# A DRAM-to-DRAM copy moved to another place in SyncE's order, behind the second half's scores

## The diff under test

SyncE's list of a step goes from copy, load, transpose to load, transpose, copy. The copy of group t waits for both halves of group t's first scores (`s_psum`), in place of the transposed maximum of group t-1 (`maxT_psum`).

```diff
             def copy_x(t):
 
                 wait(sp, copied, 16 * t)
-                wait(sp, maxT_psum, t)
+                wait(sp, s_psum, DC * (t + 1))
                 nc.sync.dma_start(out.rearrange("(g b) n d -> g (b n) d", b=G)[t],
                                   x.rearrange("(g b) n d -> g (b n) d", b=G)[t]).then_inc(copied, 16)
...
-            ORDER = ("C0 X0 T0").split()
+            ORDER = ("X0 T0 C0").split()
             FIRST = ("T0 X0 C0").split()
             LAST = ("D0+ D1+").split()
```

## The computation

```python
h = jnp.maximum(_layernorm(x, axis=-1), 0.0)
x = x + _L0_gnn_ref(h, adj, adj, L0_gnn_b)      # one max over features for each node
h = jnp.maximum(_layernorm(x, axis=-1), 0.0)
x = x + _L1_gnn_ref(h, ...)                     # 8 heads of masked attention, projection,
return x                                        # then o + layernorm(o)

# inside _L1_gnn_ref
attn = jnp.einsum('bhnd,bhmd->bhnm', q, k) * scale
attn = jnp.where(attn_mask[None, None] == 0, -jnp.inf, attn)
attn = jax.nn.softmax(attn, axis=-1)
o = jnp.einsum('bhnm,bhmd->bhnd', attn, v).transpose(0, 2, 1, 3).reshape(b, n, d)
o = o @ w_proj + b_proj
```

## Where the time went without the edit

| | |
|---|---|
| median of 2 runs | 790.28 us (785.23 to 795.33) |
| profiled execution, its own time | 777.74 us |
| its span | 775.7 us |
| TensorE busy | 715.5 us (92%) |
| VectorE busy | 613.9 us (79%) |
| ScalarE busy | 506.3 us (65%) |
| GpSimd busy | 399.5 us (51%) |
| chain of waits | PE 88%, issue 4%, DVE 3%, DMA 2% |
| DMA | 70.49 MB, mean 91 GB/s |

### Profiler output for the unedited kernel

One profiled execution on the slowest core, in us unless ns is written; L12 is line 12 of the kernel. 1 busy time (PEld: TensorE's weight loads), 2 busy tenths in 40 slices (PEclk: granted clock), 3 DMA queues, 4 the chain that ended last, 5 costly groups with the idle time before them and its releaser, 6 DMA issues.

```text
span 775.7 us, 37342 instructions
## 1 busy us (share of the span) xinstructions
PE 715.5 (92%) x16133; PEld 489.9 (63%) x16133; DVE 613.9 (79%) x1482; ACT 506.3 (65%) x1159; POOL 399.5 (51%) x723
## 2 busy tenths in 40 slices
PE   6799999999998999899989998999999998899972
PEld 2366766667665666666556675666777665666651
DVE  3658888888787898787677887898888967777746
ACT  4366787777666777656766676777776666665551
POOL 5325555565454556455444654556555644544336
PEclk9899999999999999999999999999999999999995
DMA  7332455444444554434534354554444445342222
GB/s 186 108 86 71 98 112 112 103 94 87 100 92 86 112 103 95 81 89 80 112 83 85 85 110 85 112 108 88 95 99 92 105 84 105 62 79 36 30 30 55
DMA packets 102819, 70.49 MB, mean 91 GB/s; under 512 B 68368, under 2 KB 101904, under 8 KB 102160
## 3 DMA queue, kind: packets, MB, share of 16 engines
q1 hardware_dynamic: 86288, 51.85, 26.6%
q0 software_dynamic: 16368, 16.25, 16.0%
HBM read 34.54 MB, written 33.03 MB: 87 GB/s over the span
## 4 chain that ended last, share of the span: by engine, by line
PE 88%; issue 4%; DVE 3%; DMA 2%; ACT 1%; POOL 1%; SPq 1%; DVEq 0%; POOLq 0%; ACTq 0%
PE a_ps L346 22%; PE sum_ps L468 11%; PE a_ps L358 11%; PE pv_ps L438 8%; PE sum_ps L441 7%; PE sc_ps L417 7%; PE sc_ps L389 7%; PE sc_ps L367 6%; PE a_ps L328 5%; PE pv_ps L453 2%; PE sc_ps L421 2%; DMA x_sb<-in_x 1%; DVE smax L692 1%; DMA out<-y_sb 1%; ACT p_sb L572 1%
## 5 line engine op out<-in xcount | busy, mean ns | idle before, releaser
L572 ACT ACTIVATE p_sb<-sc_ps 128x512 f32<-128x512 f32 x256 | 142.7, 602 | 58.6 <-PE sc_ps L421 58.6
L692 DVE TENSOR_REDUCE smax<-sc_ps 128x4 f32<-128x512 f32 x256 | 158.5, 681 | 7.4 <-PE sc_ps L389 7.3
L872 POOL TENSOR_TENSOR oT_lo<-oT,oT_hi 128x256 f16<-128x256 f32 x128 | 84.8, 674 | 121.7 <-ACT oT_hi L585 121.7
L346 PE MATMUL a_ps<-hT,w_hi 128*128 128x512 f16 x512 | 135.4, 388 | 6.7 <-DVE qk_lo L680 3.6
L680 DVE TENSOR_TENSOR qk_lo<-a_ps,qk_hi 128x512 f16<-128x512 f32 x128 | 86.3, 674 | 24.3 <-ACT qk_hi L559 22.5
L438 PE MATMUL pv_ps<-p_sb,v_sb 128*32 128x128 f32 x2048 | 105.1, 276 | 0.4 <-DVE oT L725 0.4
L441 PE MATMUL sum_ps<-p_sb,sel_sum 128*32 128x128 f32 x2048 | 104.2, 273 | 0.0
L866 POOL TENSOR_TENSOR h_parts<-h_sb,h_parts 128x256 f16<-128x256 f32 x128 | 84.5, 678 | 31.0 <-ACT h_parts L535 29.2
L725 DVE TENSOR_TENSOR oT<-pv_ps,pv_sb 128x512 f32<-128x512 f32 x64 | 44.3, 692 | 62.8 <-PE pv_ps L453 62.8
L565 ACT ACTIVATE cpart<-sc_ps,max_flag 128x128 f16<-128x128 f32 x32 | 11.8, 367 | 115.4 <-PE sc_ps L395 115.4
L527 ACT ACTIVATE h_sb<-x_sb,shift,rstd 128x256 f32<-128x256 f32 x128 | 78.3, 614 | 7.0 <-POOL shift L859 7.0
(11 more groups left out here) (112 smaller groups left out, 1782.8 us busy)
## 6 DMA issues: line engine op xcount, KB each, us to landing
x_sb<-in_x SPq DMA_DIRECT2D x32, 512.0 KB, 4.0
out<-in_x SPq DMA_DIRECT2D x31, 512.0 KB, 3.7
out<-y_sb POOLq DMA_DIRECT2D x31, 512.0 KB, 6.0
w_sb<-in_L_gnn_w_qkv SPq DMA_DIRECT2D x1, 768.0 KB, 7.0
hT<-h_parts SPq DMA_TRANSPOSE x33, 4.6
out<-y_sb SPq DMA_DIRECT2D x2, 256.0 KB, 2.1
wp_sb<-in_L_gnn_w_proj SPq DMA_DIRECT2D x1, 256.0 KB, 5.3
gamma_sb<-in_L_gnn_ln_gamma SPq DMA_DIRECT2D x1, 128.0 KB, 5.6
```

The lines of the kernel that those rows point to most:

```text
L346: mm = nc.tensor.matmul(a_ps[c % 2][:].rearrange("p (b n) -> p b n", b=G), w[:, dc, col:col + P], hT[:, par, part, :, dc], start=(k == 0), ...
L572: nc.scalar.activation(p_sb[:, j, i], sc_ps[i][:], ACT.Exp, scale=SCALE).then_inc(p_ready, 1)
L692: nc.vector.tensor_reduce(smax[:, i, 0, j], sc_ps[i][:], AX.X, ALU.max).then_inc(smax_ready, 1)
L872: nc.gpsimd.tensor_tensor(oT_lo[:, b], oT[:, b], oT_hi[:, b], ALU.subtract).then_inc(olo_ready, 1)
```

## On the chip

New time over old: 0.9623, so faster.

| | before | after |
|---|---|---|
| median | 789.68 us (776.04 to 795.33, 10 runs) | 753.27 us (751.35 to 756.9, 11 runs) |
| profiled execution, its own time | 777.74 us | 753.27 us |
| its span | 775.7 us | 751.4 us |
| TensorE busy | 715.5 us (92%) | 709.4 us (94%) |
| "issue" in the chain of waits | 4% | 2% |

The ratio is 0.9623, 95% interval 0.958 to 0.9665: faster. The instruction lists of all engines but SyncE are the same, and so are the DMA packets (102,819, 70.49 MB); only the copy's place among SyncE's issues differs.

The account below looks back on a forecast made before the run. The prediction took TensorE, busy 92% of the span, as the bound: 777.74 us less 33 us gives 745 us if all long steps become short; counting on most, it expected 758 us, between 742 and 798.

Parts of the forecast that it names:

- The long steps hold late instruction fetches: TensorE's first scores and transposed scores: "issue" pieces of 1.55 and 0.74 us in long steps are late instruction fetches over DMA.
- The copy holds the fetch, and 3.5 us of room are enough: Copy issued some 3.5 us earlier lands at about 417.3, not 420.7 us; a fetch queued behind it should arrive in time.
- If all long steps become short, 33 us go; most of them should: Whole span: 11 of 29 step distances above 24 us exceed 21.5 us by about 33 us together; most should become short.
- The floor: Whole kernel with all long steps short: the profiled 777.74 us loses 33 us and becomes 745 us.
- The second stall: The 0.74 us "issue" piece inside the first scores of a long step, also taken for a late instruction fetch.
- the 2.7 us of a long step: Stall per long step, which the strongest case against the change puts into nearly every step, 30 x 2.7 us.
- The strongest rival: At the copy's new place: the fetch stalls nearly every step by 2.7 us, 826 us in all; slower was given 0.15.
- The other rival: In SyncE's step: the store's issue, not the copy, causes the stalls, so nothing changes; within 2% was given 0.29.

## Review

### Why the prediction was right

**Main cause.** The change made the kernel faster, from 789.68 to 753.27 us (ratio 0.9623, 0.958 to 0.9665), because the copy's DMA packets no longer stand in the way of an instruction fetch of TensorE that is late already. TensorE's instructions arrive by DMA in packets of 16 KB, about 256 each, and it can stall where it goes from one packet to the next, the packet boundary. The next fetch mostly starts within 1 us behind a boundary; a late one starts about 4 us behind it, or later. In the profiled executions these stalls fell from 31.4 to 10.9 us, which is 20.5 of the 24.5 us between the two. Two runs pin it down. With 24 tiny matmuls ahead of the first step, which move the boundaries so that no packet is used up in under 4.8 us, the kernel took 739.89 us with the copy in its old place and 739.61 us in its new one: with no late fetch the copy's place is worth nothing. With the boundaries as they were and the copy 1.3 us later than before in place of 3.5 us earlier, it took 751.89 us, beside 783.79 us for the kernel before measured with it. So the gain does not come from being earlier, but from the copy's packets not being in flight when the late fetch would start.

**The long steps hold late instruction fetches.** Right. Steps came in 21.5 us and 24.1 to 25.5 us, and the extra time sat in pieces of "issue" inside runs of matmuls, where no wait is written. The gaps above 0.6 us, 22 in the trace before, all fall on position 193 to 196 of the 256 instructions of a packet. The Trainium skill, page "Runtime: NRT & Kernel Launch", section "Instruction fetch mechanics", has instructions refilled in blocks of 16 KiB, 256 instructions, over a DMA queue of the sequencer's own; the trace agrees (128 packets, 2.10 MB, for 32,814 instructions of TensorE). The same section calls the cost of crossing a block mostly hidden; here the gap was up to 2.3 us.

**The copy holds the fetch, and 3.5 us of room are enough.** Right in the first part, for the late fetches: before, they started within 0.3 us of the end of the copy's packets (420.12 beside 420.24 us in one step). The Trainium skill, page "DMA: Bandwidth & Descriptors", section "Queues, rings and completion order", has each DMA engine take turns between queues a whole packet at a time; a copy of 16 packets of 32 KB, 1.2 to 2.0 us each, and a fetch that starts as they end agree with that. The trace does not show which packets share a DMA engine, and for the store, with its many small packets, the agreement is not seen (below). The second part is the step that was only half right. The fetch behind the moved copy is in time in about half of the steps, starting about 2.1 us behind its boundary in place of 0.7 us. In 15 steps it is late by itself, 4.0 us behind its boundary with DMA idle, and leaves a gap of 0.6 to 1.0 us in place of 1.5 to 2.3 us. So the number of long steps did not fall (11 to 15 in the two traces); each became 2 us shorter.

**If all long steps become short, 33 us go; most of them should.** The long steps became shorter but not short. The profiled time fell by 24.5 us and not 33 us, since the late fetches stayed. The floor was put at 745 us; the kernels without a late fetch took 740 us. That 753.27 us lies only 5 us below the 758 us forecast is in part luck. The kernel before is said to hold more long steps in its median run than in its profiled one. Only the latter was traced, so this is not shown; the spread fits it, as the kernel before took 762 to 802 us over all runs, while the kernels without late fetches kept within 1.2 us.

**The second stall.** A long step has a stall of about 1.8 us and a second one of 1.0 us some 6 us later. The forecast counted the second in the 2.7 us of a long step without a reason. The traces suggest one. Before, in one such step, the first stall of 1.8 us pushed the next boundary to 422.43 us, just ahead of the store's data (422.8 us), and the fetch started only near the store's end, at 425.90 us (its last packet ended at 426.46 us): 1.00 us of stall at 428.25 us. After, the first stall is 0.8 us shorter, the next fetch starts at 409.19 us, as the store begins, and nothing is lost. So a saving of 0.8 us at the first stall brought 1.8 us in this step. Over the whole trace 11.9 us were saved at the first stall and 8.5 us at the second. That the store's data hold the fetch was not tried by itself.

**The strongest rival: the fetch is asked for just when the copy now starts.** It is: the moved copy's packets start within 0.4 us of the boundary, and from the ninth step on every fetch that is in time starts as they end, 1.8 to 2.2 us behind the boundary. But TensorE needs that packet only 5.7 us behind the boundary, and it was in by then, so the forecast stall of 2.7 us in nearly every step did not follow. At another place such a stall does arise. With SyncE's order changed alone, the copy's packets came mostly 3.1 to 4.1 us before the new place, on the fetch of the packet that TensorE goes through fastest, in some 3 to 4 us; a new stall arose in the value units in nearly every step from the ninth on, and the kernel took 779.32 us beside 789.59 us for the kernel before (ratio 1.001, 0.9943 to 1.0076), so nearly all of the gain was lost. The other rival, that the store's issue was behind the stalls and not the copy, falls with the copy moved 1.3 us later: the store stayed where it was, and the first gap fell from 1.5 to 2.3 us to 0.6 to 1.2 us.

**Left open.** Why the fetch at the boundary in the value units (the one ahead of the first stall) starts either under 1 us or 4.0 us behind it, with DMA idle, was not tried by itself. At this boundary it goes with how the packet before arrived: where that one was in less than 1.5 us before TensorE began it, the next fetch was late in every such case of the six traces, where it was in over 1.7 us before, never (in between both occur). The run with moved boundaries, where every packet was in at least 1.8 us before and none was late, fits this. It is no general rule: behind a first stall the packet was in only 1.2 to 1.4 us before TensorE went on, and in the changed kernel 14 of 15 such fetches came 1.1 to 1.5 us (once 2.4 us) behind the boundary and cost nothing.

### What to carry to other kernels

Where equal steps of a long unrolled kernel come in two lengths, and the surplus is "issue" inside a run of small instructions, count instructions modulo the size of an instruction packet: if the gaps fall on one position, the fetch is late. Then place bulk transfers where their packets are not in flight when that fetch starts, and look at the other fetches of the step too, or move the boundary into a less dense part of the step with a few cheap instructions ahead of the loop; here that was worth more (740 us) than moving the copy (753 us). Neither engines' busy shares nor the mean DMA rate (91 GB/s before, 94 GB/s after) show any of this.

### What the runs showed of the hardware

- 24 matmuls of 8 columns, 48 instructions in some 33,000, took the median from 789.59 to 739.89 us (ratio 0.9523), by the place of the boundaries.
- At the boundary in the value units, a late instruction fetch did not begin earlier than 3.9 us behind it, in one step of the changed kernel with no packet of any queue in flight between 403.52 us and its start at 405.70 us; one in time, with nothing in its way, began mostly after 0.2 to 0.9 us (1.4 us at most).
- In the kernel before, the 12 instruction fetches asked for behind a first stall of over 1 us, where the accumulating store (512 packets of 1,024 bytes) was beginning, started in its last 0.6 us, 2.9 to 3.7 us behind the boundary. This is not always so: in the changed kernel one began 1.5 us and one 2.4 us behind the store's start, with more than 3 us of it still to come.
- Where TensorE had to wait for a packet, 1.2 to 1.6 us lay between the packet's end and TensorE's next instruction.
